# A fused embedding, scan and routed-FFN kernel: bias as vector additions, 52 routed slots, and first-layer chunks placed among the loop's last steps

## What was changed

Six things are done. (1) The bias matmuls of the second layer are gone. Expert 0's bias is added to each tile's row by VectorE in the common stage, a routed expert's by VectorE in its slot, from a row that the sync engine broadcasts to 128 partitions for each slot. (2) The common stage stores each tile's sum to the output as well as to `ffn_rows`; tokens of expert 0 get no slot, and there are 52 slots. (3) Rows are gathered four slots ahead into six buffers, before two ahead into four. (4) Chunks 0 and 1 of the common stage's first layer for group 0 are issued within and behind step 31 of the scan, chunk 2 behind step 32; the common stage uses other PSUM banks. (5) The turned columns are loaded two groups ahead, behind the stores, before one ahead and in front of them. (6) The sorting runs three steps later.

```diff
-SLOTS = (TOKENS + EXPERTS * (SLOT - 1)) // SLOT
+OWN = EXPERTS - 1
+SLOTS = (TOKENS + OWN * (SLOT - 1)) // SLOT
-SLOTS_AT_ONCE = 4
+SLOTS_AT_ONCE = 6
+SLOTS_AHEAD = 4
...
+C_BANK, C_OUT, COUNT_BANK, HOT_BANK = (4, 6), (2, 3), 0, 1
+        FIRST_LAST = GROUPS + 1
+        def drain_and_common(eng, step, common, ended=None):
+            step(Group(FIRST_LAST // 2, FIRST_LAST % 2))
+            step(Group((FIRST_LAST + 1) // 2, (FIRST_LAST + 1) % 2))
+            if ended:
+                ended(eng)
+            pipeline(eng, common, 0, C_LOOP0, C_LOOP1, GROUPS + 1)
...
             def load_c_rows(group):
                 dram, rows_ = row_block(group)
                 at_least(sp, st_base[group.par], 16 * group.j)
+                at_least(sp, st_out[group.par], 16 * GT * group.j)
                 sp.dma_start(rows_[:, :, 0:D], dram[:, :, D:2 * D]).then_inc(ld_rows[group.par], 16)
...
+            def store_out(group):
+                for k in range(tiles_of(group)):
+                    tile = group.n * GT + k
+                    n0 = tile * POS_TILE + (N_PATCH if tile < TEXT_TILES else -N_TEXT)
+                    n = POS_TILE if tile < TEXT_TILES else min(POS_TILE, N_PATCH - n0)
+                    sp.dma_start(out[:, n0:n0 + n, :].rearrange("b n d -> n b d"),
+                                 c_rows[group.par][0:n * TIMES, k, 0:D]).then_inc(st_out[group.par], 16)
+
             def common_step(group):
                 nxt, prv = group.shift(1), group.shift(-1)
-                if valid(nxt):
+                if group.n < 0:
                     load_cols(nxt)
+                    load_cols(group.shift(2))
                 if valid(prv):
                     store_base(prv)
+                    store_out(prv)
+                if group.n >= 0 and valid(group.shift(2)):
+                    load_cols(group.shift(2))
                 if valid(nxt):
                     load_c_rows(nxt)
...
+            common_step(Group(-1, 1))
+            step(Group(GROUPS // 2, GROUPS % 2))
+            sp.wait_ge(y2_done, GT * GROUPS)
+            step(Group(FIRST_LAST // 2, FIRST_LAST % 2))
+            step(Group((FIRST_LAST + 1) // 2, (FIRST_LAST + 1) % 2))
+            loop_ended(sp)
+            for n in range(GROUPS + 1):
+                common_step(Group(n // 2, n % 2))
+            sp.wait_ge(rt_done, 1)
+            for n in range(SLOTS):
+                t = Group(n // SLOTS_AT_ONCE, n % SLOTS_AT_ONCE, SLOTS_AT_ONCE)
+                e = sp.value_load(expert_ids[0:1, n:n + 1], min_val=1, max_val=EXPERTS - 1)
+                at_least(sp, bias_added, 2 * (n - SLOTS_AT_ONCE + 1))
+                sp.dma_start(b2_row[t.r], b2_rows[bass.ds(e, 1), :].to_broadcast([P, D])).then_inc(f_bias[t.r], 16)
...
             pool.wait_ge(st_base[1], 16 * (GROUPS // 2))
+            pool.wait_ge(st_out[0], 16 * GT * (GROUPS // 2))
+            pool.wait_ge(st_out[1], 16 * (GT * (GROUPS // 2) - 1))
...
-                if slot_valid(t.shift(2)):
-                    gather(t.shift(2))
+                if slot_valid(t.shift(SLOTS_AHEAD)):
+                    gather(t.shift(SLOTS_AHEAD))
...
# VectorE, common stage: between low_half(0) and low_half(1)
+                def add_bias():
+                    at_least(dve, c_w_done, 2 * (prv.n + 1))
+                    for k in range(tiles_of(prv)):
+                        dve.scalar_tensor_tensor(c_rows[prv.par][:, k, 0:D], b2_common[:, :], c_w[prv.par][:, k:k + 1],
+                                                 c_rows[prv.par][:, k, 0:D], ALU.mult, ALU.add).then_inc(c_bias, 1)
...
# VectorE, slots: before low_half(2)
+                if slot_valid(prv):
+                    dve.wait_ge(f_rows[prv.r], 32 * (prv.j + 1))
+                    dve.wait_ge(f_bias[prv.r], 16 * (prv.j + 1))
+                    for k in range(2):
+                        base = tok_row[prv.r][k][:, D:2 * D]
+                        dve.scalar_tensor_tensor(base, b2_row[prv.r], tok_row[prv.r][k][:, 2 * D:ROW_W], base, ALU.mult, ALU.add).then_inc(bias_added, 1)
...
# TensorE
-                        nc.tensor.matmul(o, lo, W2hi[:, 0, c, :], start=False, stop=False)
-                    nc.tensor.matmul(o, g_scale_row[:, :], b2h[:, 0, :], start=False, stop=True).then_inc(c2_mm, 1)
+                        last = nc.tensor.matmul(o, lo, W2hi[:, 0, c, :], start=False, stop=c == FCH - 1)
+                    last.then_inc(c2_mm, 1)
...
-            common_pipeline(pe, common_step)
+            step(Group(FIRST_LAST // 2, FIRST_LAST % 2), lambda: common_step(Group(0, 0), 0))
+            common_step(Group(0, 0), 1)
+            step(Group((FIRST_LAST + 1) // 2, (FIRST_LAST + 1) % 2))
+            common_step(Group(0, 0), 2)
+            pipeline(pe, common_step, 1, C_LOOP0, C_LOOP1, GROUPS + 1)
...
-                    for k in range(2):
-                        nc.tensor.matmul(ps[:, 5 + k, 0:D], g_scale_row[:, :], b2h[:, bass.ds(ep, 1), :], start=False, stop=True).then_inc(two_mm, 1)
```

More of the change, by code:

```diff
@@ L289, in build_kernel @@
         mixed = [[ex.take(D) for _ in range(2)] for _ in range(2)]
+        b2_row = [ex.take(D) for _ in range(SLOTS_AT_ONCE)]
         rt = Area(max(co.at, ex.at))
         fE = [rt.take(SLOT // 2).bitcast(f16) for _ in range(2)]
[L293 to L296, removed]
+        onehot = rt.take(OWN * TILES).rearrange("p (e k) -> p e k", e=OWN)
+        running = rt.take(OWN * TILES)
+        no_add = rt.take(OWN * TILES)
+        to_slot = rt.take(OWN * TILES).rearrange("p (e k) -> p e k", e=OWN)
         iota_q = rt.take(P // 2).bitcast(bf16)
@@ L300, in build_kernel @@
         row_p1 = rt.take(1)
-        seg0, count, before, total_e, tiles_e, tile_end, slot0 = [rt.take(EXPERTS) for _ in range(7)]
-        slot, is_pad = [rt.take(TILES) for _ in range(2)]
+        seg0, count, before, total_e, tiles_e, tile_end, slot0 = [rt.take(OWN) for _ in range(7)]
+        slot, is_pad, is_common = [rt.take(TILES) for _ in range(3)]
         slot_q, slot_i = [rt.take(TILES // 2).bitcast(bf16) for _ in range(2)]
@@ L504, in low_of, with lg_bank @@
             return n // 2 - 2 if isinstance(n, int) and 4 <= n < SPLIT_END and n % 2 == 1 else None
-        def common_pipeline(eng, step):
-            pipeline(eng, step, -1, C_LOOP0, C_LOOP1, GROUPS + 1)
+        FIRST_LAST = GROUPS + 1
[5 more added lines that the diff above has]
+            pipeline(eng, common, 0, C_LOOP0, C_LOOP1, GROUPS + 1)
+        def lg_bank(group):
+            return 0 if isinstance(group.n, int) and group.n > FIRST_LAST else LG_BANK
         def tiles_of(group):
@@ L522, in slot_pipeline @@
         def slot_pipeline(step):
-            for n in range(-3, SLOTS + 2):
+            for n in range(-1 - SLOTS_AHEAD, SLOTS + 2):
                 step(Group(n // SLOTS_AT_ONCE, n % SLOTS_AT_ONCE, SLOTS_AT_ONCE))
@@ L637, in step @@
                     sp.wait_ge(bias_v, 4)
[L638 to L641, removed]
+                    for r, half in enumerate((b1_hi, b1_lo)):
+                        sp.dma_start(b1_rows[r].rearrange("(p c) -> p c", c=B1C), half[:, :]).then_inc(st_b, 16)
+                    sp.dma_start(b2_rows.rearrange("e d -> (e d)").rearrange("(p c) -> p c", c=B2R), b2_s[:, :]).then_inc(st_b, 16)
+                    sp.wait_ge(st_b, 48)
                     sp.dma_start(W1E[DK1:E_ROWS, :, :].rearrange("a e f -> a (e f)"), b1_rows).then_inc(ld_experts, 16)
-                    sp.dma_start(b2h[0:2, :, :].rearrange("a e f -> a (e f)"), b2_rows).then_inc(ld_experts, 16)
+                    sp.dma_start(b2_common[:, :], b2_rows[0:1, :].to_broadcast([P, D])).then_inc(ld_experts, 16)
             def first_rows(n):
@@ L657, in _ @@
             sp.wait_ge(st_emb[1], 16 * 8)
-            for n in range(SPLIT_END, GROUPS + 3):
-                step(Group(n // 2, n % 2))
-            loop_ended(sp)
             def load_cols(group):
@@ L996, in step @@
                     act.activation(W2hi[:, e].rearrange("p c d -> p (c d)"), stage[:, 2 * D_FF:STAGE], ACT.Identity, scale=scale[:, 3:4]).then_inc(cv_hi, 1)
-            pipeline(act, step, loop0=SPLIT_END)
+            pipeline(act, step, loop0=SPLIT_END, last=FIRST_LAST)
             def common_step(group):
@@ L1005, in common_step @@
                         b = c_pair(group, i)
+                        if isinstance(group.n, int) and group.n == 0 and i == 0:
+                            act.wait_ge(y2_done, GT * GROUPS)
+                            act.wait_ge(G_mm, GROUPS)
                         at_least(act, c1_mm, GT * group.n + i + 1)
                         at_least(act, c_lo_done, GT * group.n + i - 1)
-                        act.activation(c_g32[b][:, :, 0:w], ps[:, 2 * b:2 * b + 2, 0:w], ACT.Gelu, scale=inv_h[:, 0:1]).then_inc(c_gelu, 1)
+                        act.activation(c_g32[b][:, :, 0:w], ps[:, C_BANK[b]:C_BANK[b] + 2, 0:w], ACT.Gelu, scale=inv_h[:, 0:1]).then_inc(c_gelu, 1)
                         at_least(act, c_gelu, GT * group.n + i + 1)
```

(81 more changed lines are left out.)

77 lines of the change are left out of this document (48 added, 29 removed).

## The program it belongs to

```python
def _L0_ffn_ref(x, Ws, bs, W1, b1, W2, b2):
    ...
    route_prob = jax.nn.softmax(xt @ Ws + bs, axis=-1)
    p = jnp.max(route_prob, axis=-1)
    routes = jnp.argmax(route_prob, axis=-1)
    h = jax.nn.gelu(jnp.einsum('td,edf->tef', xt, W1) + b1, approximate=False)
    out = jnp.einsum('tef,efd->ted', h, W2) + b2
    common = out[:, 0, :]
    sel = jnp.take_along_axis(out, routes[:, None, None], axis=1)[:, 0, :]
    scaling = (p / jax.lax.stop_gradient(p))[:, None]
    pe = p[:, None]
    final = jnp.where((routes == 0)[:, None], common * scaling, pe * sel + (1.0 - pe) * common)
    return final.reshape(B, S, d)
...
h = _L0_tok_ref(x, L0_tok_W, L0_tok_b)
h = jnp.concatenate([h, txt], axis=1)
h = h + _L0_attn_ref(_layernorm(h, axis=-1), ...)
h = h + _L0_ffn_ref(_layernorm(h, axis=-1), ...)
```

## Baseline

| | |
|---|---|
| median of 3 runs (lowest, highest) | 1431.34 us (1430.17, 1432.13) |
| the profiled execution | 1434.4 us, span 1432.7 us |
| mean granted clock of TensorE | 0.970 |
| TensorE (matmul) busy | 1309.4 us, 91% of the span |
| VectorE busy | 951.6 us, 66% |
| ScalarE busy | 874.1 us, 61% |
| GpSimd busy | 714.9 us, 50% |
| first to last matmul of the common stage's first layer begins, about | 726.6 to 1038 us |
| routed stage's first layer, first to last matmul begins | 1054.9 to 1412.1 us |

### Profiler output for the unedited kernel

One profiled execution on the slowest core, in us unless ns is written; L12 is line 12 of the kernel. 1 busy time (PEld: TensorE's weight loads), 2 busy tenths in 40 slices (PEclk: granted clock), 3 DMA queues, 4 the chain that ended last, 5 costly groups with the idle time before them and its releaser, 6 DMA issues.

```text
span 1432.7 us, 34454 instructions
## 1 busy us (share of the span) xinstructions
PE 1309.4 (91%) x11551; PEld 1104.0 (77%) x11551; DVE 951.6 (66%) x2323; ACT 874.1 (61%) x1610; POOL 714.9 (50%) x848
## 2 busy tenths in 40 slices
PE   5986899999999999999778899999969999999996
PEld 5974677777777777777656677778859999999995
DVE  3865878888888889888645777444435555545553
ACT  2312578888888888887545444555535565556553
POOL 5002567777777777777400655000035566566653
PEclk9998999999999999999879999999989999999998
DMA  8975213333333332221223222323323232233330
GB/s 200 250 200 157 74 43 105 108 117 121 121 119 108 119 109 76 78 83 67 92 79 98 79 80 80 105 79 104 92 65 87 85 86 84 80 90 89 85 92 21
DMA packets 110133, 143.52 MB, mean 100 GB/s; under 512 B 11554, under 2 KB 89229, under 8 KB 109878
## 3 DMA queue, kind: packets, MB, share of 16 engines
q1 hardware_dynamic: 96936, 109.60, 25.4%
q0 software_dynamic: 12992, 32.28, 8.4%
q10 hardware_dynamic: 80, 0.00, 0.0%
HBM read 95.11 MB, written 48.45 MB: 100 GB/s over the span
## 4 chain that ended last, share of the span: by engine, by line
PE 55%; DVE 16%; issue 9%; DMA 7%; ACT 6%; POOL 4%; SPq 1%; DVEq 0%; POOLq 0%; ACTq 0%
PE ps L1863 12%; PE ps L1814 8%; PE ps L1661 4%; PE ps L1883 4%; PE ps L1884 4%; PE ps L1885 4%; PE ps L1683 3%; DVE arena L1242 3%; DMA arena<-in_L_ffn_W_dram 2%; PE ps L1695 2%; PE ps L1827 2%; PE ps L1829 2%; PE ps L1828 2%; PE ps L1665 2%; POOL arena L834 2%
## 5 line engine op out<-in xcount | busy, mean ns | idle before, releaser
L1551 DVE SCALAR_TENSOR_TENSOR arena<-arena,g_scale 128x512 f16<-128x512 f32 x159 | 119.2, 750 | 135.5 <-ACT arena L1024 135.5
L843 POOL DMA_INDIRECT arena<-ffn_rows,arena x106 | 109.5, 1033 | 190.3 <-issue 190.0
L1021 ACT ACTIVATE arena<-ps,inv_h 128x512 f32<-128x512 f32 x159 | 107.3, 675 | 156.2 <-PE ps L1863 156.2
L1863 PE MATMUL ps<-arena,w_all 128*128 128x256 f16 x1590 | 186.1, 275 | 2.0 <-DVE arena L1561 2.0
L1511 DVE SCALAR_TENSOR_TENSOR arena<-arena,g_scale 128x768 f16<-128x768 f32 (+1 forms) x90 | 92.0, 1031 | 133.6 <-ACT arena L1011 133.6
L1008 ACT ACTIVATE arena<-ps,inv_h 128x768 f32<-128x768 f32 (+1 forms) x90 | 79.9, 888 | 152.9 <-PE ps L1814 152.9
L1863 PEld LDWEIGHTS ps<-arena,w_all 128*128 x1590 | 154.9, 98 | 22.7 <-issue 2.5
L1814 PE MATMUL ps<-arena,w_all 128*128 128x384 f16 (+1 forms) x900 | 159.4, 330 | 12.5 <-DMA arena<-n_cols 12.5
L851 POOL DMA_INDIRECT out_dram<-arena x106 | 107.5, 1014 | 125.9 <-DVE arena L1567 107.6
L1883 PE MATMUL ps<-w_all,arena 128*128 x636 | 156.5, 246 | 1.0 <-DVE arena L1567 1.0
L1884 PE MATMUL ps<-w_all,arena 128*128 x636 | 156.5, 246 | 0.0
(11 more groups left out here) (288 smaller groups left out, 3333.1 us busy)
## 6 DMA issues: line engine op xcount, KB each, us to landing
ffn_rows<-arena SPq DMA_DIRECT2D x30, 576.0 KB, 3.6
arena<-in_txt_dram SPq DMA_DIRECT2D x128, 96.0 KB
arena<-in_L_ffn_W_dram SPq DMA_DIRECT2D x18, 576.0 KB, 5.9
w_all<-in_x_dram SPq DMA_DIRECT2D x16, 588.0 KB
n_cols<-arena SPq DMA_DIRECT2D x30, 288.0 KB, 3.2
arena<-n_cols SPq DMA_DIRECT2D x30, 288.0 KB, 3.2
ffn_rows<-arena SPq DMA_DIRECT2D x29, 289.5 KB, 2.7
arena<-ffn_rows SPq DMA_DIRECT2D x29, 288.0 KB, 2.9
```

The source lines that it names most:

```text
L1551: dve.scalar_tensor_tensor(g_lo[t.par][:, cs, :], g32[i].rearrange("p (c t) -> p c t", c=2), g_scale[:, 0:1], g_hi[t.par][:, cs, :], ALU.m ...
L1863: last = nc.tensor.matmul(o, W[0:n, bass.ds(e, 1), c * P:(c + 1) * P], r, start=m == 0, stop=m == 4)
```

## Expected

TensorE was taken to set the time in both touched stages, nearly without a gap in the routed one. Savings of 6.9 + 8.6 + 6 + 9 + 8 - 2 = 36.5 us gave 1395 us, range 1385 to 1411 us.

## Timing with the edit

Run time went down by 2.6%.

The changed kernel takes 1395.85 us (median of 4 runs, 1394.12 to 1397.12) against 1431.74 us beside it: a ratio of 0.9742, with a 95% interval of 0.9727 to 0.9758, or 36 us less. The profiled execution took 1396.44 us, its span is 1394.5 us, and the mean granted clock of TensorE is 0.973 (before 0.970).

What follows compares the result with a forecast made beforehand.

Steps and rivals of the forecast that it cites:

- One slot less: Routed stage: TensorE's 53 slots run nearly without a gap at 6.87 us a step, so one fewer removes 6.9 us.
- Each bias matmul moves the stream by 0.083 us: TensorE, both stages: removing bias matmuls saves 8.6 us in the slots and 6 us counted of 7.4 in the common stage.
- Loading columns two groups ahead: Common stage: removes about 8 of TensorE's 12.5 us of column waits, the rest turning into waits for GpSimd's marks.
- the strongest way to the other side: Common stage: buffer reloads wait for slowly landing scattered output stores; 30 steps grow by 1.4 us each, 42 us, giving 1437 us.
- 9 us at the start of the common stage: With early columns, two of group 0's three chunks fill drain waits; the rest skip the last column store and load: 9 us.
- 2 us for the wait before the first gather: Before the slots: the first gather waits for two more stores, and bias rows load beside it, costing 2 us.
- VectorE has room for the additions at 66% busy: Both stages: VectorE takes over the bias additions and has room for them at 66% busy.
- the sum of 36.5 us: Whole kernel: predicted total saving, 6.9 + 8.6 + 6 + 9 + 8 - 2 = 36.5 us.

## Review

### Why the prediction was right in its sum, and which steps of it missed

The main cause of the gain is work taken from a TensorE that hardly ever idles in the routed slots (busy for all of 1100 to 1300 us): from the first to the last first-layer matmul of the slots the time fell from 357.2 to 340.6 us. One slot less is 6.9 us of it by the step of 6.87 us; this part was read from the trace and not tried alone. The two bias matmuls of each slot are the other half. With matmuls of zeros put back in their place, the slots took 8.7 us more. With the 7.4 us of the common stage's bias matmuls at the same price, fewer matmuls make about 23 of the 38.2 us between the two spans, an estimate.

- **Each bias matmul moves the stream by 0.083 us: 8.6 us in the slots, and 6 us counted of 7.4 in the common stage.** Right in the slots (8.7 us). In the common stage the steps between groups that wait for nothing went from 9.6 to 9.4 us, which is three matmuls of this price, so the full 7.4 us fit better than the 6. The matmuls of zeros gave 4.4 us there, in part because the changed kernel waits 0.8 us more in this stage and runs 3.4 us of it at a granted clock of half, where the one with zeros does not.
- **Loading columns two groups ahead removes about 8 of the 12.5 us that TensorE waited for columns.** This step missed, by counting one wait twice. 4.8 of the 12.5 us are the wait from 721.7 us to the stage's first matmul at 726.6 us, the same idle time for which the start of the stage was priced. Only 7.6 us lie in the stage itself, and they fell to 3.3 us, 4.3 us less. With 7.4 us of matmuls and 1.3 us less wait for the marks that GpSimd writes for the sorting, this adds up to 13.0 us, against the 12.7 us by which the common stage's second layer ran shorter. Yet the place of the column loads was worth far more than was said. With the loads put back behind the wait for the output stores, the common stage grew by 28.9 us and the kernel took 1426.96 us. That is the danger that was named as the strongest way to the other side (a buffer's reload behind the scattered stores, 1.4 us a step and 1437 us in all). It is real, at about 1 us a step, and the place of the column loads is what kept it off.
- **9 us at the start of the common stage: two of the first group's three chunks (ten first-layer matmuls each) fall into idle time of the scan's last steps, and the rest need not wait for the last column store and a load behind it.** This step missed in its first half. The stretch shrank by 5.7 us, and issuing all three chunks behind the scan's last step cost only 0.8 us of it. With the chunks early, TensorE waits 3.1 us for ScalarE, which finishes the scan first and starts its first GELU at 723.8 us, and then takes 7.50 us for 30 matmuls, at a granted clock of 0.50 until almost 730 us; 10 take 1.63 us at full clock. The second half of the reason fits the trace: the last column store (2.08 us) and the load behind it (2.75 us) no longer stand in front of the first layer. That part was not tried alone.
- **2 us for the wait before the first gather.** Too small: 3.7 us. Six loads of bias rows go out beside the first gather, which then lands in 5.66 us. With these loads held back until it had landed, it took 3.08 us and the gap shrank by 2.4 us.
- **VectorE has room for the additions at 66% busy.** It had room, but a cost on GpSimd was put at nothing. An addition that runs when a gather begins, or begins at most 0.09 us into it, makes the gather 2.3 us long and not 1.0 us, in most slots. With rows gathered two slots ahead into four buffers, as before the change, the slots took 356.2 us, 15.6 us more; the same without the routed bias took 341.7 us.
- **Not in the sum at all: gathering four ahead.** The stretch at the very end is 6.6 us shorter. GpSimd's last drain takes 11.2 us before the change and 4.6 us after it. In two further runs that gathered two ahead it was 10.8 us, and the kernels ended 13.1 us after their last second-layer matmul, not 6.9. And it guards the gain in the slots, as it hides the long gathers.

So the sum of 36.5 us met the measured 36 us (38.2 us between the two spans) partly by luck. The start came 3.3 us lower than said, the common stage 1.3, and the gap before the first gather cost 1.7 more; against that the slots gave 1.1 us more than said, and what follows their last first-layer matmul, which was not in the sum, 6.9 us.

The Trainium skill's page "GPSIMD Engine Reference" (section 8, Key points) says that GpSimd shares its SBUF interfaces with VectorE and contends with VectorE instructions that have two SBUF inputs. By that rule the bias additions, which have two, can hold the gathers. The traces agree and show when: in the kernel that gathers two ahead, the 25 gathers whose additions began before them or at most 0.09 us into them took 1.65 to 2.37 us, and the 25 whose additions began 0.12 us into them or later took 1.02 us (median).

### What to carry to other kernels

When work is moved from a full engine to others, price it by the step of the stream (0.083 us here, not the 246 ns that one matmul shows), and then look at what the move does to the other engines: here the additions of most slots made a gather on GpSimd 2.3 us long in place of 1.0 us, and only a deeper prefetch hid it. An overlap in time with something else (here the issue of a load) is not yet the cause: look for a case with the one and without the other. Before two waits are added up, look whether one of them is part of the other. On an engine that issues transfers in order, what the next step needs first must not stand behind a wait for stores. Read the stretch after the last useful instruction too: here it was 13.5 us and could be halved.

### What the runs showed of the hardware

- A gather on GpSimd is held by VectorE instructions with two inputs in SBUF that run when it begins. In six kernels 245 gathers take over 1.1 us, most of them 2.3 us, where a float32 addition runs at their start or begins at most 0.092 us into them; with the additions later, they take 1.0 to 1.1 us. No run tried the additions without the loads; the parting is read from the traces. The gather ends about 0.9 us after the last instruction of such a run on VectorE. For the product of 128x512 alone the border lies earlier: begun 0.10 to 0.51 us before the gather it holds it, begun 0.07 us before it or later it does not.
- The granted clock of TensorE took part in what early work was worth at the start of the common stage: 0.50 until almost 730 us with the early chunks, after a stretch from 715 to 720 us in which TensorE was busy for 1.73 us, and full from 723 us without them.
- GpSimd's drain at the end took 11.2, 10.8 and 10.8 us in three kernels that gather two slots ahead, and 4.6 us in all five that gather four ahead, although the scatters before it are the same. Distance and number of buffers were changed together, and what the drain waits for was not found.
